# First expert layer: dense iterations over all experts replaced by blocks of 128 routed rows, with dense iterations before and behind

## The diff under test

The eight experts' share of the first expert layer (11 of the 17 tiles) is computed for routed rows only. Every layer-normed token is written twice by indirect DMA from GpSimd into a DRAM area that holds 1024 rows for each expert, at the place that running sums give it (matmuls with a triangle and with ones); the area is filled with zeros before. A table of 23 blocks of 128 rows says where each block starts and which expert it has. Each block is read by a DMA whose address comes from a register, turned, multiplied with that expert's weights in SBUF (offset from a register), gated, turned again, multiplied down, and written to DRAM; GpSimd then gathers two rows for each token, and VectorE adds them with their weights. The weights of all eight experts (1216 x 8 values in each partition) are kept in SBUF. The shared expert stays dense: 6 tiles for each half of the tokens, all six of the first half and two of the second in front of the blocks, the other four as eight iterations of 256 tokens behind. The broadcast of routing weights is gone from this layer.

```diff
+SHARED = MOE[0][0] * MOE[0][2] // P
+CAP = TOK
+NB = (TOK * MOE[0][1] + MOE[0][0] * (P - 1)) // P
+WE = 2 * KD * MOE[0][2] + 2 * DIM
...
+    w_all = at(23296, MOE[0][0] * WE)
...
+    T0 = MOE_TILES[0] - SHARED
+    AHEAD = 2
...
-            whole = T if half == 0 else T - 3
+            whole = T if half == 0 else (AHEAD, T - 3)[s]
...
+    F0H1, F0B, F0END = T0, T0 + AHEAD, 2 * T0 + T0 - AHEAD
...
+        def places(self, pe, r):
+            bk, E, o = bank[7], MOE[0][0], 32 * r
+            pe.wait_ge(s_one, 4)
+            pe.wait_ge(s_pl, MK[r])
+            if r == 0:
+                pe.wait_ge(s_xres.sem, 4)
+            else:
+                pe.wait_ge(ln_xT, 4 + 4)
+            mm = nc.tensor.matmul(bk[:, o:o + 32], causal_t[:], dp.mk[:, r, :, :].rearrange("p t e -> p (t e)"),
+                                  start=True, stop=False, skip_group_check=True)
+            for l in range(3):
+                mm = nc.tensor.matmul(bk[:, o + E * (l + 1):o + 32].rearrange("p (t e) -> p t e", e=E), ones[:],
+                                      dp.mk[:, r, l:l + 1, :].to_broadcast([P, 3 - l, E]),
+                                      start=False, stop=(r == 0 and l == 2), skip_group_check=True)
+            if r == 1:
+                mm = nc.tensor.matmul(bk[:, o:o + 32].rearrange("p (t e) -> p t e", e=E), ones[:],
+                                      dp.mks[:, 0:1, :].to_broadcast([P, 4, E]), start=False, stop=True, skip_group_check=True)
+                for q in range(2):
+                    mm = nc.tensor.matmul(bk[:, 64:64 + E], ones[:], dp.mks[:, q, :], start=(q == 0), stop=(q == 1),
+                                          skip_group_check=True)
+            mm.then_inc(s_pf, 1)
...
+        def place_rows(self, dve, r):
+            c, step = scr[r], self.step
+            dve.wait_ge(s_pl, PS[r])
+            for k in range(2):
+                ins = nc.vector.scalar_tensor_tensor(out=dp.tk[:, k, :, :], in0=c.lg[:], scalar=float(k), in1=dp.pos[:, r, :, :],
+                                                     op0=ALU.is_equal, op1=ALU.mult)
+                s_r.by(ins)
+            dve.wait_ge(s_r.sem, s_r.n)
+            step(dve, nc.vector.tensor_reduce(dp.sf, dp.tk, AX.X, ALU.add))
+            nc.vector.tensor_copy(sidx[:, r, :, :], dp.sf).then_inc(s_pl, 1)
...
+            nc.vector.tensor_scalar(tab[:, 0, :], dp.row, float(E * CAP // P), float(P), ALU.min, ALU.mult).then_inc(s_tab, 1)
+            nc.vector.tensor_scalar(tab[:, 1, :], dp.ej, float(E - 1), float(WE), ALU.min, ALU.mult).then_inc(s_tab, 1)
...
+        def block_turn(self, pe, j):
+            pe.wait_ge(s_cb[j % 3], 16 * (j // 3 + 1))
+            if j == 0:
+                pe.wait_ge(s_sy, 1)
+            else:
+                pe.wait_ge(s_bxe, j)
+            for k in range(KD):
+                mm = nc.tensor.transpose(b_x[:, k * P:(k + 1) * P], xg[:, j % 3, k * P:(k + 1) * P], ident[:])
+            mm.then_inc(s_bx, 1)
+        def block_gate_up(self, pe, j, off):
+            pe.wait_ge(s_bxe, j + 1)
+            if j == 0:
+                pe.wait_ge(s_we, n_we)
+                pe.wait_ge(s_silu, F0B - 1)
+            elif j == 1:
+                pe.wait_ge(s_silu, F0B)
+            else:
+                pe.wait_ge(s_bm, j - 1)
+            w = w_all[:, bass.ds(off, 2 * KD * FE)].rearrange("p (y k n) -> p k y n", y=2, k=KD)
+            for k in range(KD):
+                mm = nc.tensor.matmul(b_gu[j % 2][:, 0:2 * FE].rearrange("p (y n) -> p y n", y=2), xgT[:, j % 2, k, :], w[:, k, :, :],
+                                      start=(k == 0), stop=(k == KD - 1))
+            mm.then_inc(s_bg, 1)
+        def block_hidden(self, pe, j):
+            pe.wait_ge(s_bm, j + 1)
+            if j == 0:
+                pe.wait_ge(s_sy, 1)
+            else:
+                pe.wait_ge(s_bte, j)
+            for q in range(2):
+                mm = nc.tensor.transpose(b_h[0:HB, q * P:(q + 1) * P], bh[:, j % 2, q * HB:(q + 1) * HB], ident[:])
+            mm.then_inc(s_bt, 1)
+        def block_down(self, pe, j, off):
+            pe.wait_ge(s_bte, j + 1)
+            if j == 0:
+                pe.wait_ge(s_h, F0B - 1)
+            else:
+                pe.wait_ge(s_bye, j)
+            w = w_all[0:HB, 2 * KD * FE:][:, bass.ds(off, 2 * DIM)].rearrange("p (q n) -> p q n", q=2)
+            for q in range(2):
+                mm = nc.tensor.matmul(b_yb[:, 0:DIM], bhT[0:HB, j % 2, q, :], w[:, q, :], start=(q == 0), stop=(q == 1))
+            mm.then_inc(s_bd, 1)
+        def block_x(self, act, j):
+            act.wait_ge(s_bx, j + 1)
+            if j >= 2:
+                act.wait_ge(s_bg, j - 1)
+            nc.scalar.copy(xgT[:, j % 2, :, :], b_x[:, 0:DIM].rearrange("p (k n) -> p k n", k=KD)).then_inc(s_bxe, 1)
+        def block_silu(self, act, j):
+            act.wait_ge(s_bg, j + 1)
+            if j >= 2:
+                act.wait_ge(s_bm, j - 1)
+            nc.scalar.activation(bs[:, j % 2, :], b_gu[j % 2][:, 0:FE], ACT.Silu).then_inc(s_bsi, 1)
+        def block_y(self, act, j):
+            act.wait_ge(s_bd, j + 1)
+            if j >= 3:
+                act.wait_ge(s_st[j % 3], 16 * (j // 3))
+            nc.scalar.copy(yo[:, j % 3, :], b_yb[:, 0:DIM]).then_inc(s_bye, 1)
+        def block_store(self, act, j):
+            act.wait_ge(s_bye, j + 1)
+            act.dma_start(rows_out[j * P:(j + 1) * P, :], yo[:, j % 3, :]).then_inc(s_st[j % 3], 16)
+        def block_mul(self, dve, j):
+            dve.wait_ge(s_bsi, j + 1)
+            dve.wait_ge(s_bg, j + 1)
+            if j >= 2:
+                dve.wait_ge(s_bt, j - 1)
+            nc.vector.tensor_tensor(bh[:, j % 2, :], bs[:, j % 2, :], b_gu[j % 2][:, FE:2 * FE], ALU.mult).then_inc(s_bm, 1)
+        def block_h(self, dve, j):
+            dve.wait_ge(s_bt, j + 1)
+            if j >= 2:
...
+        def add_rows(self, dve, q):
+            dve.wait_ge(s_ga[min(q, 2)], 128 if q >= 2 else 64)
+            dve.wait_ge(s_sy, 4 if q == 3 else 3 if q == 1 else 2)
+            for k in range(2):
+                for n in (2 * q, 2 * q + 1):
+                    b, half, u = n // 4, n // 2 % 2, n % 2
+                    src = (xn, xg1)[k]
+                    ins = nc.vector.scalar_tensor_tensor(out=x_sb[:, n, :], in0=src[:, n, :],
+                                                         scalar=dp.wk[:, half, k, 2 * b + u:2 * b + u + 1], in1=x_sb[:, n, :],
+                                                         op0=ALU.mult, op1=ALU.add)
+                    if k == 0:
+                        s_cx.by(ins)
+                if k == 0:
+                    dve.wait_ge(s_cx.sem, s_cx.n)
+            s_xres.by(ins)
...
+            zeros = attn0.zeros.unsqueeze(1).to_broadcast([P, 13, DIM])
+            for q in range(5):
+                sp.dma_start(rows_in.rearrange("(a p) d -> p a d", p=P)[:, 13 * q:13 * q + 13, :], zeros).then_inc(s_zf, 16)
             sp.wait_ge(attn0.s_xyd, 16)
             sp.wait_ge(attn0.s_xy, 16)
+            for i in range(SHARED):
+                for a, b, e in cuts_of(0, i):
+                    o = e * WE + i * P + a - e * FE
+                    dst = w_all[:, e * WE:e * WE + 2 * KD * FE].rearrange("p (q n) -> p q n", n=FE)
+                    sp.dma_start(dst[:, :, i * P + a - e * FE:i * P + b - e * FE],
+                                 io["w_gu0"][i].rearrange("p (q n) -> p q n", n=P)[:, :, a:b]).then_inc(s_we, 16)
+            back = io["w_dn0"].rearrange("i p d -> (i p) d")
+            for e in range(MOE[0][0]):
+                dst = w_all[0:HB, e * WE + 2 * KD * FE:(e + 1) * WE].rearrange("p (q d) -> p q d", q=2)
+                sp.dma_start(dst, back[e * FE:(e + 1) * FE, :].rearrange("(q p) d -> p q d", p=HB)).then_inc(s_we, 16)
             sp.dma_start(cosT, io["cosT"]).then_inc(s_cs, 16)
...
+            sp.wait_ge(s_rows, SC)
+            sp.wait_ge(s_tab, 2)
+            for j in range(NB):
+                if j >= 3:
+                    sp.wait_ge(s_bx, j - 2)
+                row = sp.value_load(tab[0:1, 0, j:j + 1], min_val=0, max_val=MOE[0][0] * CAP)
+                sp.dma_start(xg[:, j % 3, :], rows_in[bass.ds(row, P), :]).then_inc(s_cb[j % 3], 16)
+                if j == 2:
+                    for L in range(T0 + 3, NL0):
+                        self.load_gu(sp, L)
+                        self.load_dn(sp, L)
...
+            pool.wait_ge(s_zf, ZF)
+            for r in range(2):
+                pool.wait_ge(s_pl, SX[r])
+                pool.wait_ge(ln_xn, NT + 4 * r + 4)
+                for l in range(4):
+                    for k in range(2):
+                        nc.gpsimd.indirect_dma_start(rows_in, bass.IndirectOffsetOnAxis(ap=sidx[:, r, k, l:l + 1], axis=0),
+                                                     xn[:, l // 2 * 4 + 2 * r + l % 2, :], None).then_inc(s_rows, 16)
+            pool.wait_ge(s_tab, 3)
+            for j in range(3):
+                pool.wait_ge(s_st[j], NBL[j])
```

(175 more changed lines are left out.)

276 lines of the change are left out of this document (169 added, 107 removed).

## The program it belongs to

```python
n = 1024; E, TOPK = 8, 2; F_MOE, F_SHARED = 176, 704
xf = x.reshape(-1, 256)                       # layer-normed attention output
probs = softmax(xf @ gate_w.T, axis=1)
top_p, top_i = top_k(probs, TOPK)
combine = zeros((n, E)).at[arange(n)[:, None], top_i].set(top_p)
h = silu(einsum('nc,efc->enf', xf, expert_fc1)) * einsum('nc,efc->enf', xf, expert_fc2)
y = einsum('ne,enc->nc', combine, einsum('enf,ecf->enc', h, expert_proj))
shared = silu(xf @ shared_fc1.T) * (xf @ shared_fc2.T) @ shared_proj.T
y = y + sigmoid(xf @ shared_gate_w.T) * shared
```

## The kernel as it stood

| what | value |
|---|---|
| median of 3 runs | 948.51 us (947.78 to 948.94) |
| the profiled execution: time, span | 950.24 us, 948.2 us |
| TensorE matmul busy (PE) | 887.3 us, 94% |
| TensorE weight load busy (PEld) | 609.5 us, 64% |
| VectorE busy (DVE) | 479.0 us, 51% |
| ScalarE busy (ACT) | 301.4 us, 32% |
| GpSimd busy (POOL) | 130.8 us, 14% |
| granted TensorE clock, mean | 0.984 |
| moved by DMA | 66.55 MB, mean 70 GB/s |

### Its profile

How to read it: one execution, slowest core, us unless ns; L and a number is a source line. 1 busy time by engine, 2 the same in 40 slices (tenths; PEclk the granted TensorE clock), 3 DMA queues, 4 the chain that set the end, 5 groups by cost and what they waited for, 6 DMA issues and landing times.

```text
span 948.2 us, 11946 instructions
## 1 busy us (share of the span) xinstructions
PE 887.3 (94%) x4333; PEld 609.5 (64%) x4333; DVE 479.0 (51%) x1039; ACT 301.4 (32%) x584; POOL 130.8 (14%) x213
## 2 busy tenths in 40 slices
PE   5977788889999999997999999999999999999998
PEld 3545566667565656675777777677676565656557
DVE  5769777666323242255646555656644343222223
ACT  3855555544322121124332333333240221111110
POOL 3646143121000000001111111111110000000000
PEclk9988899999999999999999999999999999999999
DMA  4002100020434444300121011101022434454441
GB/s 127 1 2 45 48 20 1 2 67 1 141 121 128 123 128 122 101 21 17 59 65 34 23 34 35 34 26 31 23 58 80 137 116 132 124 151 126 124 126 52
DMA packets 48317, 66.55 MB, mean 70 GB/s; under 512 B 6866, under 2 KB 27090, under 8 KB 48132
## 3 DMA queue, kind: packets, MB, share of 16 engines
q1 hardware_dynamic: 48260, 65.80, 23.5%
HBM read 63.58 MB, written 1.15 MB: 68 GB/s over the span
## 4 chain that ended last, share of the span: by engine, by line
PE 78%; DVE 7%; ACT 3%; issue 2%; POOL 2%; DMA 1%; DVEq 0%; ACTq 0%
PE bank L590 14%; PE bank L560 14%; PE bank L570 14%; PE bank L746 8%; PE bank L712 7%; PE bank L628 5%; PE bank L615 5%; PE bank L1403 2%; DVE sh L1887 2%; PE bank L1357 1%; PE bank L638 1%; DVE arena L1839 1%; POOL arena L1679 1%; PE bank L1380 1%; PE bank L1305 1%
## 5 line engine op out<-in xcount | busy, mean ns | idle before, releaser
L855 DVE TENSOR_TENSOR arena<-arena,bank 128x512 f32<-128x512 f32 (+1 forms) x84 | 54.5, 649 | 260.5 <-PE bank L570 257.6
L590 PE MATMUL bank<-arena 128*128 128x256 f32 x624 | 148.4, 380 | 1.0 <-DVE arena L860 1.0
L775 ACT ACTIVATE arena<-bank 128x512 f32<-128x512 f32 (+1 forms) x84 | 47.5, 567 | 318.3 <-PE bank L560 318.2
L590 PEld LDWEIGHTS bank<-arena 128*128 128x128 f32 x624 | 118.3, 190 | 46.1 <-issue 31.6
L560 PE MATMUL bank<-xnT,arena 128*128 128x512 f32 (+1 forms) x336 | 147.8, 562 | 0.0
L570 PE MATMUL bank<-xnT,arena 128*128 128x512 f32 (+1 forms) x336 | 147.7, 562 | 0.0
L570 PEld LDWEIGHTS bank<-xnT,arena 128*128 128x128 f32 x336 | 63.8, 190 | 70.1 <-issue 68.9
L539 POOL TENSOR_TENSOR arena<-arena,causal_t 128x256 f32<-128x256 f32 x64 | 45.1, 727 | 343.4 <-ACT arena L829 343.4
L824 ACT ACTIVATE arena<-bank 128x512 f32<-128x512 f32 (+1 forms) x96 | 46.8, 524 | 137.4 <-PE bank L712 137.4
L560 PEld LDWEIGHTS bank<-xnT,arena 128*128 128x128 f32 x336 | 62.8, 190 | 39.2 <-issue 34.9
L746 PEld LDWEIGHTS bank<-arena 128*128 128x128 f32 x640 | 77.9, 195 | 6.9 <-DVE arena L872 3.8
(11 more groups left out here) (174 smaller groups left out, 1008.4 us busy)
## 6 DMA issues: line engine op xcount, KB each, us to landing
arena<-in_w_gu SPq DMA_DIRECT2D x78, 256.0 KB, 2.6
arena<-in_w_dn SPq DMA_DIRECT2D x78, 128.0 KB, 2.1
arena<-cw_rows SPq DMA_DIRECT2D x32, 256.0 KB, 3.3
arena<-in_wq SPq DMA_DIRECT2D x32, 128.0 KB, 2.2
arena<-in_wo SPq DMA_DIRECT2D x32, 128.0 KB, 2.0
arena<-cw_rows SPq DMA_DIRECT2D x12, 224.0 KB, 3.2
arena<-cw_rows SPq DMA_DIRECT2D x20, 128.0 KB, 2.9
arena<-cw_rows SPq DMA_DIRECT2D x11, 192.0 KB, 2.9
```

The costliest lines, as they stand in the source:

```text
L590: mm = nc.tensor.matmul(Y[s][half][l // 2][:, (l % 2) * DIM:(l % 2 + 1) * DIM], hh[:, M % 3, j * P:(j + 1) * P], w_dn[:, slot_of(M), :], s ...
L775: nc.scalar.activation(sg[:, M % 2, 0:n], ring(M)[0][:, 0:n], ACT.Silu).then_inc(s_silu, 1)
L855: nc.vector.tensor_tensor(tt[:, M % 2, 0:n], sg[:, M % 2, 0:n], ring(M)[1][:, 0:n], ALU.mult).then_inc(s_mu, 1)
```

## Forecast, written ahead of the run

The prediction took TensorE to set the time in the first expert layer. From 948.5 us it took off 56.5 for columns and 3 for the broadcast wait, and added 21 for waits, adding and register loads: 910 us, range 892 to 935.

## Measured

The edit saved 4.7% of the run time.

The kernel after takes 904.23 us (903.65 to 904.95, 4 runs) where the kernel before takes 948.73 us: a ratio of 0.953 (0.9514 to 0.9547), 44.5 us less.

A forecast was written before the change was run, and what follows sets the result against it.

The forecast's parts named there:

- TensorE's columns: First expert layer: 34 full dense iterations (175.8 us) become 12 (62.0 us) plus 23 blocks (57.3 us), saving TensorE 56.5 us.
- The head of the layer: Ahead of the first down product: the 3.91 us wait for broadcast routing weights goes, counted as 3 us saved.
- The waits before the blocks: Second half's routing, eight scatters and a first block read must end within eight dense iterations; 4 us given back.
- The tail: Behind the blocks: gathers for four pairs of tiles, adding and a layer norm against 20.7 us of half iterations; 7 us lost.
- The first heads of the second attention: VectorE's adding inside these heads was estimated to give back 3 us.
- The register loads: In the block loop: registers loaded by TensorE for each block, 0.3 us each, 7 us given back.

## Looking back

### Why the prediction was right, and which terms were off

The kernel took 904.23 us where 910 us were predicted, with 892 to 935 us as the range.

**The main cause: TensorE's columns.** The first expert layer was bound by TensorE before and after, and the change takes matmul columns away from it. The prediction set 34 full dense iterations of 5.17 us against 12 of them and 23 blocks of 2.49 us, a saving of 56.5 us. The blocks take 2.49 us each with TensorE busy for 50.89 of 51.00 us. With each block's down products done twice the kernel took 924.42 us, 20.2 us more than 904.23, against 23 x 0.87 = 20.0 us of added TensorE work: all of it shows. In the profiles the stretch that holds these iterations and blocks shrank by 48.3 us, from 188.88 to 140.56 us, and the time of the program by 44.5 us.

**The head of the layer, 3 us predicted.** The wait for the broadcast routing weights was to vanish. With the broadcast alone taken from the kernel before it took 947.38 us, a ratio of 0.9977 (0.9965 to 0.9989), about 2 us. The 3.91 us of that load were mostly covered: TensorE did gate and up of three iterations ahead of the first down product and stood for 0.86 us.

**The waits before the blocks, 4 us predicted.** TensorE stood for 1.94 and 1.47 us, 3.4 us in all. The first is the chain of the routing, eight scatters at 1.26 us and a block read; the second is SyncE's DMA queue, in which the fourth block's read stood behind a weight load that waited for its slot. I had not seen the second one and had the sum by luck.

**The tail, 7 us predicted.** This was the wait behind the blocks for gathers, adding and a layer norm. TensorE stood for 3.6 us. The gathers were in time; the adding and the layer norm's own chain on VectorE and ScalarE ended last. The step was right in kind and mis-sized.

**The first heads of the second attention, 3 us predicted for VectorE's adding.** They take 3.66 us more (43.61 us against 39.95), and the prediction had only a part of it. The first keys and values took 2.0 + 1.0 us longer, at a granted clock of 0.50 in the keys, behind the idle time of the tail; no term stood for that. With that gap filled by unused matmuls the clock in the keys was 1.00, and the heads took 42.17 us: 1.4 us less, and still 2.2 us more than before. In these 2.2 us VectorE's adding and the layer norm behind it stand in the chain, and TensorE waited 2.32 us for VectorE, and 0.44 us of them are a turn of the layer norm that used to stand ahead of the heads. What the adding costs by itself was not measured. That the idle time makes the slow clock is shown: without the filling the keys took 3.75, 3.40 and 3.23 us in three traces, with it 1.95. (The Trainium skill, TensorE: Matmul & The Clock Gate, section "What's actually happening", says that the throttled clock is the default state and that activity lifts it; these windows agree.)

**The register loads, 7 us predicted.** The prediction took 0.3 us for each of 23 loads, a price with no row behind it. This is the step that failed: with one load for each block a block takes 2.49 us, the sum of its matmuls, so the load costs nothing. Nor would it have been safe to leave such loads out. With three more loads for each of 20 blocks the kernel took 928.75 us, 24.5 us more, or 0.41 us each on average: beyond the first, the loads no longer all hide, and the loop goes from 2.49 to 3.62 us a block. (The Trainium skill, Runtime: NRT & Kernel Launch, section "Instruction fetch mechanics", gives about 200 ns for each register of the loads that the runtime puts in; these are the kernel's own loads from SBUF, and the 0.41 us measured for each added one is what holds here.)

**Left out of the sum:** the running sums and counts on TensorE, 2.3 us by their pieces in the chain (0.14 + 0.65, then 0.14 + 0.65 + 0.24 + 0.44), partly paid by two turns of routing weights, 0.44 us each, that are gone. About 1.7 us of the profiled span is no effect of the change: one set of scores late in the second attention took 3.85 us in the profile of before and 2.16 us in that of after.

**Why 44.5 us and not 56.5.** Up to the first keys of the second attention TensorE's idle time rose by 5.5 us (2.21 to 7.75 us) and its other work by 2.5 us, and the first heads took 3.7 us more. The prediction gave back 21 us for waits, adding and register loads. The terms for the register loads and the tail were 10 us too high together, and the running sums, the slow clock and a head of 2 us instead of 3 went the other way: that 910 us lay so near is in part errors that cancel. Whether the idle times can be shortened was not tried.

### What to carry to other kernels

Where TensorE is busy for the whole of a stretch, price a change of algorithm by matmul columns: the sum held to 0.01 us a block. Then look at the seams, where dense work in front must outlast the scatters and dense work behind must outlast gathers and layer norm; a wait at a seam shows twice, as idle time and as slower matmuls after it, though filling the gap with unused matmuls gained nothing here (904.99 us against 904.23). One register load for each block can be free while four are not, so test such a hidden cost by multiplying it, and read the queue order of one engine's DMA issues for a load that waits ahead of the one that is needed.

### What the runs showed of the hardware

The granted clock after an idle gap is not the same each time. Scores behind one and the same wait of 2.2 us late in the second attention took 3.85 us in the kernel before (granted clock 0.56), 3.85 us with the gap behind the last dense iteration filled (0.56), 3.84 us without the broadcast (0.58), 3.44 us with the down products doubled (0.64), and 2.16 us at full clock both in the kernel after and with three more register loads a block, in code that is alike in all six. A difference of 1.7 us between two single traces of this program therefore proves nothing.

An indirect DMA of 128 rows of 1 KB holds GpSimd for 0.96 us in most cases with 0.30 us between two, for scatters and gathers alike; the rows have landed 2.4 us after the start of a scatter and 2.7 to 2.8 us after that of a gather (medians). With 32 of them GpSimd is busy for 30 us more (130.8 to 160.6 us).
